# Paired head groups for the weighted values and row sums of a two-layer cross attention

## The diff under test

The weighted values and row sums go two groups at a time: attend(0), attend(1), row_sums(0), row_sums(1) after head 9, and the same for groups 2 and 3 after all heads and the first four V matmuls. They alternate between the banks PV and EB; the pair sums alternate between two buffers. On ScalarE the four moves of K's first half stand ahead of exp(8) in one piece. On VectorE attended(0) and attended(1) move behind others, q_low(1) stands before attended(2), and maxima 0 to 3 stand before attended(2), 4 and 5 between it and attended(3). V's matmuls are spread over scores 0 to 7, and the output product's first half follows scores 8 to 11 (6 to 9 before), waiting for all four scaled groups, since it shares EB. GpSimd's out_low(0) follows add 13.

```diff
@@ -138,6 +138,7 @@
         rstd = sb("rstd", [P, KC])
 
         o32 = a32
+        pair_sums = [pts[:, :, :], pg32[:, :, :]]
         x1T = xs[:, :, :].rearrange("p a (k t) -> p a k t", k=KN)
         aT = cs[:, :, :].rearrange("p a (k t) -> p a k t", k=KN)
         xk = xs[:, :, :].rearrange("p a (k n) -> p a k n", k=KC)
@@ -412,10 +413,10 @@
 
                         after(pool, exp_done, cb, k + 1)
                         if k % 4 == 0:
-                            after(pool, PV_full, cb, k // 4)
-                        pool.tensor_tensor(pts[:, k % 4, :], pt[:, k % 8, 0:C], pt[:, k % 8, C:2 * C],
+                            after(pool, PV_full, cb, max(k // 4 - 1, 0))
+                        pool.tensor_tensor(pair_sums[(k // 4) % 2][:, k % 4, :], pt[:, k % 8, 0:C], pt[:, k % 8, C:2 * C],
                                            ALU.add).then_inc(pts_done[0], 1)
-                        if k == 11:
+                        if k == 13:
                             out_low(0)
                     if nb is None:
                         out_low(0)
@@ -570,19 +571,21 @@
                     x1T_high(1)
                 if projects and not attends:
                     k_high(1)
+                if projects:
+                    for j in range(4):
+                        k_move(0, j)
                 for k in range(8, 12):
                     exp(k)
-                    if projects:
-                        k_move(0, k - 8)
                 if projects:
                     q_high(0)
+                exp(12)
+                if projects:
                     q_move(0, 0)
                     q_move(0, 1)
-                exp(12)
+                exp(13)
                 if projects:
                     q_move(0, 2)
                     q_move(0, 3)
-                exp(13)
                 exp(14)
                 exp(15)
                 if projects:
@@ -712,7 +715,7 @@
                     dve.tensor_tensor(dst, bank_[:, :].rearrange("p (a t) -> p a t", a=2), hi.bitcast(F32),
                                       ALU.subtract).then_inc(done[0], 1)
 
-                AB = [PV] if nb is not None else [PV, EB]
+                AB = [PV, EB]
 
                 def attended(g):
 
@@ -723,8 +726,7 @@
                             after(dve, aL_done, nb, 2)
                         after(dve, oL_done, cb, 0)
                     after(dve, PV_full, cb, g + 1)
-                    if len(AB) > 1:
-                        after(dve, o32_done, cb, g)
+                    after(dve, o32_done, cb, g)
                     src = AB[g % len(AB)]
                     dve.reciprocal(rec[:, :], src[:, C:2 * C]).then_inc(rec_done[0], 1)
                     after(dve, rec_done, cb, g + 1)
@@ -804,7 +806,7 @@
                     sum_x1()
                 if projects:
                     k_low(0)
-                if attends:
+                if attends and not projects:
                     attended(0)
                 if projects and attends:
                     sum_x1()
@@ -815,20 +817,28 @@
                     x1T_low(1)
                 if projects and not attends:
                     k_low(1)
+                if attends and projects:
+                    attended(0)
+                if projects:
+                    q_low(0)
                 if attends:
                     attended(1)
-                if projects:
-                    q_low(0)
                 if pb is not None:
                     stats(pb)
+                if projects:
+                    q_low(1)
+                if projects and attends:
+                    for n in range(4):
+                        maximum(n)
                 if attends:
                     attended(2)
-                if projects:
-                    q_low(1)
+                if projects and attends:
+                    for n in range(4, 6):
+                        maximum(n)
                 if attends:
                     attended(3)
                 if projects:
-                    for n in range(10):
+                    for n in range(6 if attends else 0, 10):
                         maximum(n)
                 if attends:
                     final(0)
@@ -1014,8 +1024,7 @@
 
 
                 TB = ST if nb is not None else ST + DB
-                AB = [PV] if nb is not None else [PV, EB]
-                ATTEND_AT = [5, 9, 13] if nb is not None else [7, 11, 15]
+                AB = [PV, EB]
 
                 def scores_t(k):
 
@@ -1035,9 +1044,6 @@
                     last.then_inc(ST_full[0], 1)
 
                 def attend(g):
-
-                    if cb is None:
-                        return
                     if g == 0:
                         after(pe, V_done, cb, 2)
 
@@ -1046,27 +1052,36 @@
                             after(pe, m32_done, nb, 2)
                     after(pe, exp_done, cb, 4 * g + 4)
 
-                    if g >= len(AB):
-                        after(pe, o32_done, cb, g - len(AB) + 1)
+                    if g >= 2:
+                        after(pe, o32_done, cb, g - 1)
+                    elif g == 1 and nb is not None:
+                        after(pe, AL_done, nb, 1)
                     elif g == 1:
                         after(pe, out_done, cb, 0)
-                    dst = AB[g % len(AB)]
                     for s in range(2):
                         for j in range(4):
                             h = 4 * g + j
-                            pe.matmul(dst[DH * j:DH * j + DH, 0:C], vt[:, s, DH * h:DH * h + DH],
+                            pe.matmul(AB[g % 2][DH * j:DH * j + DH, 0:C], vt[:, s, DH * h:DH * h + DH],
                                       pt[:, (g % 2) * 4 + j, s * C:(s + 1) * C], start=(s == 0), stop=(s == 1))
+
+                def row_sums(g):
                     if nb is None:
                         for s in range(2):
                             for j in range(4):
-                                last = pe.matmul(dst[DH * j:DH * j + DH, C:2 * C], ones[:, :],
+                                last = pe.matmul(AB[g % 2][DH * j:DH * j + DH, C:2 * C], ones[:, :],
                                                  pt[:, (g % 2) * 4 + j, s * C:(s + 1) * C], start=(s == 0), stop=(s == 1))
                     else:
                         after(pe, pts_done, cb, 4 * g + 4)
                         for j in range(4):
-                            last = pe.matmul(dst[DH * j:DH * j + DH, C:2 * C], ones[:, :], pts[:, j, :],
-                                             start=True, stop=True)
+                            last = pe.matmul(AB[g % 2][DH * j:DH * j + DH, C:2 * C], ones[:, :],
+                                             pair_sums[g % 2][:, j, :], start=True, stop=True)
                     last.then_inc(PV_full[0], 1)
+
+                def attend_pair(i):
+                    for g in (2 * i, 2 * i + 1):
+                        attend(g)
+                    for g in (2 * i, 2 * i + 1):
+                        row_sums(g)
 
                 def v_matmuls(lo, hi):
 
@@ -1086,7 +1101,7 @@
                                 pe.wait_ge(w_low[0], CUT_LOW[3])
 
                             if nb is not None and i == 0:
-                                after(pe, AL_done, nb, 1)
+                                after(pe, o32_done, cb, G)
                             elif nb is not None:
                                 after(pe, out_done, cb, 1)
                         if w % 6 == 0:
@@ -1098,10 +1113,15 @@
 
                 projects, attends = nb is not None, cb is not None
                 for k in range(H):
+                    if projects and attends and k == 10:
+                        q_tile(0)
                     scores_t(k)
 
-                    if attends and k in ATTEND_AT:
-                        attend(ATTEND_AT.index(k))
+                    if attends and projects and k == 9:
+                        attend_pair(0)
+                    if attends and not projects and k in (7, 11, 15):
+                        attend((k - 7) // 4)
+                        row_sums((k - 7) // 4)
                     if projects and attends:
 
                         if k == 1:
@@ -1116,8 +1136,10 @@
                             k_tile(k - 4)
                         if k == 8:
                             x1_transposed()
-                        if k in (10, 11, 12):
-                            q_tile(k - 10)
+                        if k == 10:
+                            q_tile(1)
+                        if k == 12:
+                            q_tile(2)
                         if k == 14:
                             q_tile(3)
                 if not attends:
@@ -1137,18 +1159,18 @@
                         pe.wait_ge(w_low[0], CUT_LOW[2])
                     v_matmuls(0, 4 if attends else 24)
                 if attends and projects:
-                    attend(G - 1)
-
-
-                V_AT = {0: (4, 6), 1: (6, 10), 2: (10, 13), 3: (13, 17), 4: (17, 19), 5: (19, 21), 6: (21, 24)}
```

(9 more changed lines are left out.)

## What the kernel has to compute

```python
def layer1(x1, ctx):                      # x1: (16, 256, 512), ctx: (16, 256, 512)
    a = layer_norm(ctx, ln_gamma, ln_beta)
    Q = (x1 @ Wq.T).reshape(16, 256, 16, 32).transpose(0, 2, 1, 3)
    K = (a @ Wk.T).reshape(16, 256, 16, 32).transpose(0, 2, 1, 3)
    V = (a @ Wv.T).reshape(16, 256, 16, 32).transpose(0, 2, 1, 3)
    scores = einsum("bhtd,bhsd->bhts", Q, K) * 32 ** -0.5     # masked
    out = einsum("bhts,bhsd->bhtd", softmax(scores), V)
    out = out.transpose(0, 2, 1, 3).reshape(16, 256, 512) @ Wo.T
    return x1 + tanh(gate) * out
```

## Baseline

| what | value |
|---|---|
| median of 3 runs | 777.52 us (777.34 to 779.22) |
| span of the profiled execution | 776.4 us |
| PE (TensorE matmul) busy | 751.3 us, 97% |
| DVE (VectorE) busy | 587.2 us, 76% |
| ACT (ScalarE) busy | 517.6 us, 67% |
| POOL (GpSimd) busy | 366.0 us, 47% |
| granted TensorE clock, mean | 0.985 |
| chain that ended last, by engine | PE 93%, DVE 3%, five others 1% or less each |

### One profiled run, no edit

One profiled execution on the slowest core, in us unless ns is written; L12 is line 12 of the kernel. 1 busy time (PEld: TensorE's weight loads), 2 busy tenths in 40 slices (PEclk: granted clock), 3 DMA queues, 4 the chain that ended last, 5 costly groups with the idle time before them and its releaser, 6 DMA issues.

```text
span 776.4 us, 17717 instructions
## 1 busy us (share of the span) xinstructions
PE 751.3 (97%) x5970; PEld 641.2 (83%) x5970; DVE 587.2 (76%) x1011; ACT 517.6 (67%) x870; POOL 366.0 (47%) x366
## 2 busy tenths in 40 slices
PE   3899999999999999999999999999999999999997
PEld 3788898888888888888888889888888988888874
DVE  7567787877879687777968788786887878778675
ACT  4594857668586766867667585776758577685831
POOL 6636445444545454455454445544544455445401
PEclk9789999999999999999999999999999999999999
DMA  7350422324131342513224152322414133240320
GB/s 251 96 123 30 120 58 83 74 69 122 56 95 42 90 101 65 126 56 87 50 75 116 56 128 63 82 55 69 122 56 113 56 91 69 69 122 30 73 67 28
DMA packets 33285, 64.68 MB, mean 83 GB/s; under 512 B 7009, under 2 KB 8689, under 8 KB 31217
## 3 DMA queue, kind: packets, MB, share of 16 engines
q1 hardware_dynamic: 33264, 64.41, 30.5%
HBM read 21.90 MB, written 8.40 MB: 39 GB/s over the span
## 4 chain that ended last, share of the span: by engine, by line
PE 93%; DVE 3%; DMA 1%; issue 1%; ACT 1%; POOL 1%; SPq 1%; POOLq 0%; ACTq 0%; DVEq 0%
PE C L878 24%; PE D L878 23%; PE E L878 11%; PE ST L1033 8%; PE PV L1057 7%; PE ST L998 5%; PE D L998 3%; PE PV L1067 3%; PE PV L931 2%; PE D L887 2%; PE C L956 2%; PE PV L1012 1%; DVE mx L773 1%; DMA xin<-x 1%; DMA qst<-qst 0%
## 5 line engine op out<-in xcount | busy, mean ns | idle before, releaser
L416 POOL TENSOR_TENSOR pts<-pt 128x256 f32<-128x256 f32 x240 | 174.9, 742 | 217.0 <-ACT pt L513 142.8
L513 ACT ACTIVATE pt<-ST 128x512 f32<-128x512 f32 x248 | 138.9, 587 | 105.8 <-PE ST L1033 105.8
L729 DVE RECIPROCAL rec<-PV 128x256 f32<-128x256 f32 x62 | 109.0, 1758 | 25.8 <-PE PV L1067 22.2
L773 DVE TENSOR_REDUCE mx<-ST 128x2 f32<-128x512 f32 x160 | 106.7, 683 | 12.6 <-PE ST L998 10.7
L878 PE MATMUL C<-wv,cs 128*128 128x512 f32 x384 | 109.2, 395 | 0.0
L878 PE MATMUL D<-cs,wk 128*128 128x256 f32 x768 | 102.6, 283 | 0.0
L878 PE MATMUL D<-xs,wq 128*128 128x256 f32 x768 | 100.8, 281 | 0.0
L878 PE MATMUL E<-wo,os_ 128*128 128x512 f32 x360 | 99.7, 399 | 0.2 <-DVE res L793 0.2
L878 PEld LDWEIGHTS D<-cs,wk 128*128 128x128 f32 x768 | 96.6, 191 | 0.3
L1033 PE MATMUL ST<-qst,kst 99*128 99x256 f32 x496 | 96.5, 292 | 0.0
L878 PEld LDWEIGHTS D<-xs,wq 128*128 128x128 f32 x768 | 95.0, 188 | 0.0
(11 more groups left out here) (119 smaller groups left out, 1187.0 us busy)
## 6 DMA issues: line engine op xcount, KB each, us to landing
cin<-ctx SPq DMA_DIRECT2D x16, 512.0 KB, 3.5
xin<-x SPq DMA_DIRECT2D x16, 512.0 KB, 4.4
kst<-ks SPq DMA_DIRECT2D x128, 64.0 KB
kst<-kst SPq DMA_DIRECT2D x32, 256.0 KB
qst<-gp SPq DMA_DIRECT2D x128, 64.0 KB
qst<-qst SPq DMA_DIRECT2D x32, 256.0 KB
out<-res SPq DMA_DIRECT2D x15, 512.0 KB, 3.0
pt<-wkT SPq DMA_DIRECT2D x1, 1024.0 KB, 7.3
```

The source lines that it names most:

```text
L416: pool.tensor_tensor(pts[:, k % 4, :], pt[:, k % 8, 0:C], pt[:, k % 8, C:2 * C], ALU.add).then_inc(pts_done[0], 1)
L513: act.activation(pt[:, k % 8, :], TB[k % len(TB)][:, :], ACT.Exp, scale=SCALE).then_inc(exp_done[0], 1)
L729: dve.reciprocal(rec[:, :], src[:, C:2 * C]).then_inc(rec_done[0], 1)
L773: dve.tensor_reduce(mx[:, :, n], SB[n][:, :].rearrange("p (a s) -> p a s", a=2), AX.X, ALU.max).then_inc(max_done[0], 1)
```

## Measured

Slower: a run takes 9.1% more time than it did.

The changed kernel takes 849.45 us (median of 4 runs, 847.1 to 852.0), the kernel before 777.43 us: a ratio of 1.0907, 95% interval 1.087 to 1.0944. The profiled execution took 852.0 us, with a span of 850.2 us. The direction was forecast; the size (+72 us) is more than twice the forecast of +30 us, and lies outside its range.

What follows compares the result with a forecast made beforehand. TensorE, busy 97% of the span, was taken to bound every turn. A 2.4 us wait plus 0.3 us for followers less 0.65 us of saved switches gave about +2.0 us a turn, +30 us in all: 807 us, range 792 to 821.

Steps and rivals of the forecast that it cites:

- the forecast of +30 us: Whole kernel: about +2.0 us a turn, +30 us in all, to 807 us; chance of slower 0.85.
- The gain from fewer visits to the column tiles: TensorE: entering and leaving the column tiles costs about 0.33 us; pairs leave two visits of four, saving about 10 us in 15 turns.
- the 0.65 us that were counted: TensorE, each turn: the saving from pairs leaving two column-tile visits of four.
- the 0.3 us for all the rest: Each turn: added for later scores and last transposes finding VectorE behind, and for exponentials held up by the grouped moves.
- The wait for the last scaling: Output product, sharing bank EB: TensorE arrives at 7.05 us, attended(3) ends at 9.5, so it waits about 2.4 us.
- Its 3.05 us for score 3: TensorE after the second pair: score 3 ends at 0.43 + 3 x 0.24 + 8 V matmuls of 0.235 = 3.05 us.
- what follows a wait: Behind the output product's wait: copy and maximum 6 follow, later work finds VectorE behind; 0.3 us, including exponentials held up.
- the forecast of +2.0 us: Each turn: 2.4 + 0.3 - 0.65 = about +2.0 us.
- The forecast's strongest case against itself: Output product: VectorE reaches attended(3) in time or the pair ends later, no wait, switches saved: 768 us; chance of faster 0.12.

## Looking back

### Why the prediction was wrong: the wait was right, its price was not

**Main cause.** In each full turn two groups' values and row sums are now finished together, directly ahead of the scores whose maxima VectorE must take. VectorE then has two scalings of some 2.2 us (1.76 us for the reciprocal, 0.42 us for the product) and ten maxima to do at once, and TensorE, which was never idle in a steady turn, waits 2.5 us a turn: 0.5 us at score 8 and 2.0 us at the output product, which needs the shared bank. Behind that wait TensorE's clock falls to half for 3.4 us in 11 of 14 turns, and in the other three TensorE waits 1.0 us more, for GpSimd, whose work stands behind the late scaling too. With the reciprocals of the last two groups replaced by copies of 0.41 us, which leaves their softmax division out and changes nothing else, the kernel took 801.3 us in place of 849.5, and the clock never fell in a steady turn: 48 of the 72 us hang on these two scalings being late.

**The gain from fewer visits to the column tiles: right in size, not received.** The forecast took 0.33 us for each visit saved. In the changed kernel the first pair takes 2.73 us (437.15 to 439.88) where one group took 1.44 us (401.23 to 402.67 before). The second group so adds 1.29 us; alone it took 1.61 us, with the 0.17 us that the score ahead of it took longer than others. Of the 0.33 us at least 0.32 us is there. The Trainium skill says in TensorEngine Tiling (Array Packing), Key Properties, that changing the tiling mode drains TensorE; the trace agrees, with those 0.33 us for a visit. But the second pair takes 3.05 us, as its last row sums start at 450.77 us, just when GpSimd's last sum of key halves is there:

```profile
449.29 1.43 POOL L417 TENSOR_TENSOR pg<-pt 128x256 f32<-128x256 f32 x2
```

And in the first half of the turn, where one group was attended between scores 5 and 6, TensorE now reaches score 6 early and waits for an exponential behind ScalarE's copy of x1. The chain of waits of the changed kernel has it:

```profile
430.73 1.02 ACT res L520
431.75 0.49 ACT pt L514
...
432.29 0.50 PE ST L1042 x2
```

The stretch from the product ahead of it to score 6 takes 1.80 us in place of some 1.4 us. These two waits, 0.3 and 0.4 us, eat the 0.65 us that were counted. Neither was priced by itself: the first stood at nothing, the second was part of the 0.3 us for all the rest.

**The wait for the last scaling: right.** Forecast was 2.4 us at the output product; measured are 2.48 us, in two pieces (0.49 at score 8 and 1.99 at the product). From the end of the second pair the forecast had the last scaling done after 9.5 us and TensorE at the product after 7.05 us; measured are 9.3 us (451.34 to 460.6) and, without the delay at score 8, 6.93 us. (Its 3.05 us for score 3 adds up to 3.03 us, which changes nothing.) There is some luck in the first piece, as it isn't VectorE's alone: with the scalings shortened score 8 still started 0.5 us late, released by the transfer of Q's second half. The chain behind that transfer ran over ScalarE's moves, not over VectorE, and score 8 now comes 6.67 us behind the last row sums where it came 8.11 us behind them. The forecast had no term for it.

**The step that failed: what follows a wait.** The forecast added 0.3 us a turn for all that comes behind the wait and for the exponentials, and took every matmul at full clock, as the trace before showed it in every steady turn. But the stage right behind the wait, 3.76 us of work, lost 1.62 us in a turn in which the clock fell and 1.12 us in one in which it held. In the first kind three matmuls of the output product took 1.28 us for 0.70 us, at a granted clock of 0.50. In the second TensorE started the context product 1.0 us late, as GpSimd makes the context's low part in order behind the low part of the late scaled values. The two overlap: a turn lasted 50.6 us with the fall and 49.9 us without it. So of the 4.8 us that such a turn lost, 0.7 us are the clock's alone, some 8 us of the 72 in 11 turns, and with a clock that never fell the forecast of +2.0 us would still have met +4.0 us a turn. Where nothing else stood behind the wait the full price showed: in the kernel before, with no pairs and a wait of 3.0 us made by two idle reciprocals, a turn lasted 50.6 us with the fall and 49.1 us without it, 1.6 us apart.

**What brings the fall.** The wait does, and not the pairs, as was shown from both sides: with the pairs kept and the scalings shortened the clock held in all steady turns, and in the kernel before with the two idle reciprocals it fell in 9 of 13 turns and the kernel took 842.1 us. The Trainium skill says in TensorE: Matmul & The Clock Gate, Part 1, that the clock has two states, 1.2 and 2.4 GHz, and goes to the lower when TensorE was idle. The rows of this case agree with both: the granted clock is 1.00 or 0.50 and nothing in between, but for slices in which it turns, and every fall in a steady turn starts within 2 us of the end of a wait.

**The sum, for a steady turn with a fall of the clock:** 0.49 + 1.99 for the waits, 1.62 for the stage behind them, 0.31 + 0.4 for the two small waits, 0.16 for a maximum behind the first output sum, less 0.66 saved, gives 4.3 us; measured are 50.62 - 45.85 = 4.77 us. Without a fall the stage costs 1.12 and the maximum 0.07, which gives 3.7 us; measured are 49.89 - 45.85 = 4.04 us. The last 0.3 to 0.5 us are in small steps that were not taken apart.

**Is it VectorE's order or the batching?** With both scalings put ahead of all maxima the kernel took 836.0 us: the wait at the output product went, and one of 2.4 us at score 4 came. So the order chosen costs 13 us of the 72, and in either order two scalings at once make TensorE wait more than 2 us. With only the second pair undone, the last group back in the first bank, it took 854.1 us, since that group then waited 3.5 us for the scaling before it. That run shows that the late first pair already delays VectorE (it stood idle for 2.8 us behind a cut of Q with finished sums waiting), but not what the second pair costs by itself. This stays open, as does the share of the moves of K, which were never undone alone.

**The other side.** The forecast's strongest case against itself, that the wait would vanish and 768 us result, didn't come: even with the wait taken away the kernel took 801 us, since the waits behind it came up, for the transfer of Q, the exponentials and the low part of the context on GpSimd.

### What to carry to other kernels

Two blocks of one engine put side by side also hand two blocks of work to the engine behind it, after it has stood idle; count from that moment whether it can catch up before the first engine needs the buffer. A saved 0.33 us of switching is soon paid back by a wait, so list for each engine what now lies in its order ahead of the thing waited for. When a change makes a TensorE that was never idle wait for two microseconds, add a term for its clock: here a fall cost 1.6 us where nothing else stood behind the wait, and 0.7 us where another wait would have taken its place. So before you charge time to the clock, compare turns of the same kernel with and without the fall; the mean granted clock counts the lost full-speed time, not what the kernel would win back.

### What was not expected of the hardware

A single idle stretch of 2.2 us, in a turn of some 50 us in which TensorE was busy nearly all the rest, was enough to bring half speed for 3.4 us, and the same idle stretch did so in some turns and not in others. Waits of 0.6 us and 1.1 us never did in a steady turn. Between 100 and 770 us, waits of 0.5 us and 2.0 us close together brought it in 11 of 14 turns, one of 2.4 us in 8 of 13, one of 3.0 us in 9 of 13, and one of 3.5 us in every turn.
